# Small products cut into column halves, one half a beat, and three GpSimd tasks put in another order, in a fused attention and feed-forward layer

### Which function is being tuned?

```python
xn = layernorm(x)                                        # x: (16, 512, 128), f32
q, k, v = heads(xn @ Wq + bq), heads(xn @ Wk + bk), heads(xn @ Wv + bv)   # 16 heads of 8
output = merge(softmax(q @ k.T / sqrt(8)) @ v) @ Wo + bo
rq = heads(output @ Wrq + brq)
rk, rv = heads(past @ Wrk + brk), heads(past @ Wrv + brv)                 # past: (2, 1, 256, 128)
rctx = merge(softmax(rq @ rk.T / sqrt(8)) @ rv).mean(over the 2 past states)
gate = sigmoid(concat([output, rctx]) @ Wg + bg)
s = output * (1 - gate) + rctx * gate
h = silu(xn @ w_gate.T / 127) * (xn @ w_up.T / 127)      # 384 hidden
return x + s * silu(h @ w_down.T / 127)
```

### What does the change do?

`in_parts` makes two tasks of each small product but the transposes, "past k", "past v" and "bias", each on one half of its columns (for v: two of its four row tiles). In the ten steady pairs of slots and the odd slot behind them the halves are placed singly, so that 31 of the pair's 32 beats have a small task, against 18; in the first and last slots both halves stand in one beat (`numbered`), where the second half doesn't wait for the first to be taken out. Beside that GpSimd's list in an even slot becomes max past 1, norm own, xn, max own 0, split rq, where it was max past 1, norm own, split rq, max own 0, xn; and in five of the first and last slots "split rq" goes behind the maxima split that followed it. "v" moves from the odd slot to the end of the even one. The rest of the diff counts semaphores by halves and cuts the operands of ScalarE and VectorE to the same columns.

```diff
+COLUMN_PARTS = {"q": 2, "k": 2, "v": 2, "o": 2, "rq": 2, "gate": 2, "ffn gate": 2, "ffn up": 2, "ffn y": 2}
+
+
+def in_parts(name, i):
+    kind, _, n = name.rpartition(" ")
+    if not n.isdigit():
+        kind, n = name, 0
+    parts = COLUMN_PARTS.get(kind, 0)
+    return [(f"{kind} {int(n) * parts + p}", i) for p in range(parts)] if parts else [(name, i)]
+
+
 def odd_slot(i):
 
-    small = {0: ("xnT", i + 1), 3: ("q", i + 1), 4: ("k", i + 1), 5: ("max own 1", i), 7: ("ffn gate 0", i + 1),
-             8: ("ffn up 0", i + 1), 10: ("ffn gate 1", i + 1), 11: ("gate", i - 2), 13: ("max past 0", i - 1),
-             14: ("v", i + 1)}
+    small = {0: [("xnT", i + 1)], 1: [("q 0", i + 1)], 2: [("q 1", i + 1)], 3: [("k 0", i + 1)], 4: [("k 1", i + 1)],
+             5: [("max own 1", i)], 6: [("ffn gate 0", i + 1)], 7: [("ffn gate 1", i + 1)], 8: [("ffn up 0", i + 1)],
+             9: [("ffn up 1", i + 1)], 10: [("ffn gate 2", i + 1)], 11: [("gate 0", i - 2)], 12: [("ffn gate 3", i + 1)],
+             13: [("max past 0", i - 1)], 14: [("gate 1", i - 2)], 15: [("ffn up 2", i + 1)]}
     pool = [("max own 1", i), ("split q", i + 1), ("norm past", i - 2), ("mix", i - 2), ("split k", i + 1),
             ("max past 0", i - 1), ("gated", i - 2)]
     sync = [("keep past 3", i - 2), ("sums past 1", i - 2), ("load x", i + 2), ("turn past 1", i - 2), ("max own 1", i),
@@ -150,18 +163,20 @@
 
 def even_slot(i):
 
-    small = {0: ("ffn up 1", i + 1), 2: ("ffn gate 2", i + 1), 3: ("ffn up 2", i + 1), 5: ("max past 1", i - 1), 7: ("o", i),
-             8: ("ffn y", i + 1), 10: ("rq", i), 12: ("max own 0", i + 1)}
-    pool = [("max past 1", i - 1), ("norm own", i), ("split rq", i), ("max own 0", i + 1), ("xn", i + 2)]
+    small = {0: [("ffn up 3", i + 1)], 1: [("ffn gate 4", i + 1)], 2: [("ffn gate 5", i + 1)], 3: [("ffn up 4", i + 1)],
+             4: [("ffn up 5", i + 1)], 5: [("max past 1", i - 1)], 6: [("ffn y 0", i + 1)], 7: [("o 0", i)],
+             8: [("o 1", i)], 9: [("rq 0", i)], 10: [("rq 1", i)], 11: [("ffn y 1", i + 1)],
+             12: [("max own 0", i + 1)], 13: [("v 0", i + 1)], 14: [("v 1", i + 1)]}
+    pool = [("max past 1", i - 1), ("norm own", i), ("xn", i + 2), ("max own 0", i + 1), ("split rq", i)]
     sync = [("keep own 1", i), ("sums own", i), ("store out", i - 2), ("load late", i - 1), ("turn own", i), ("keep past 0", i - 1),
-            ("max past 1", i - 1), ("keep past 1", i - 1), ("sums past 0", i - 1), ("store g", i + 1), ("turn past 0", i - 1),
-            ("keep past 2", i - 1), ("max own 0", i + 1), ("stack rq", i)]
+            ("max past 1", i - 1), ("keep past 1", i - 1), ("sums past 0", i - 1), ("turn past 0", i - 1),
+            ("keep past 2", i - 1), ("max own 0", i + 1), ("stack rq", i), ("store g", i + 1)]
     return Slot(("past", i - 1), ("own", i + 1), small, pool, sync, {3: ("own", i), 11: ("past 0", i - 1)})
...
 def numbered(*tasks):
 
-    return {b: (name, i) for i, beats in tasks for b, name in beats.items()}
+    return {b: in_parts(name, i) for i, beats in tasks for b, name in beats.items()}
...
-             listed(("max own 1", 1), ("norm own", 0), ("xn", 3), ("split rq", 0), ("max own 0", 2)),
+             listed(("max own 1", 1), ("norm own", 0), ("xn", 3), ("max own 0", 2), ("split rq", 0)),
...
+        def part_before(name, i, beat):
+
+            k = beat.index((name, i))
+            return beat[k - 1] if k and order(beat[k - 1][0])[0] == order(name)[0] and beat[k - 1][1] == i else None
+
+        def last_part(name, i, beat):
+
+            return max(nth(other, i) for other, j in beat if order(other)[0] == order(name)[0] and j == i)
+
+        def columns_of(kind, n):
+            parts = COLUMN_PARTS.get(kind, 1)
+            width = S // parts
+            return slice(n % parts * width, (n % parts + 1) * width)
...
+                Zc = Z[:, columns]
...
-                    last = nc.tensor.matmul(Z[:], wffn[:, 0, n * 128:(n + 1) * 128], xnT[:], start=True, stop=True)
+                    last = nc.tensor.matmul(Zc, wffn[:, 0, n // 2 * 128:(n // 2 + 1) * 128], xnT[:, columns], start=True, stop=True)
                 elif kind == "ffn up":
-                    last = nc.tensor.matmul(Z[:], wffn[:, 1, n * 128:(n + 1) * 128], xnT[:], start=True, stop=True)
+                    last = nc.tensor.matmul(Zc, wffn[:, 1, n // 2 * 128:(n // 2 + 1) * 128], xnT[:, columns], start=True, stop=True)
                 elif kind == "ffn y":
                     for b in range(NB):
-                        last = nc.tensor.matmul(Z[:], wffn[:, 2, b * 128:(b + 1) * 128], hT[:, b, :],
+                        last = nc.tensor.matmul(Zc, wffn[:, 2, b * 128:(b + 1) * 128], hT[:, b, columns],
...
-                        if b in slot.small:
-                            name, i = slot.small[b]
-                            small_task(name, i, before)
+                        for name, i in slot.small.get(b, ()):
+
+                            small_task(name, i, None if before and before == part_before(name, i, slot.small[b]) else before)
                             before = (name, i)
-                        if k < 2:
-                            keep_busy(FILL if M else AFTER.get(slot.small[b][0], 0) if b in slot.small else 0)
+                        if k < 2 and b in slot.small:
+                            keep_busy(FILL if M else AFTER.get(order(slot.small[b][0][0])[0], 0))
+                        elif k < 2 and M:
+                            keep_busy(FILL)
...
-                    nc.scalar.activation(tanh_f[:], Z[:], ACT.Tanh, scale=2.0 if kind == "ffn y" else 0.5).then_inc(tanh_done[kind], 1)
+                    nc.scalar.activation(tanh_f[:, columns], Zc, ACT.Tanh, scale=2.0 if kind == "ffn y" else 0.5).then_inc(tanh_done[kind], 1)
...
-                    dve.wait_ge(filled[kind], nth(name, i))
-                    nc.vector.tensor_tensor(hT[:, n, :], tanh_f[:], Z[:], ALU.mult).then_inc(emptied[kind], 1)
+                    dve.wait_ge(filled[kind], all_parts)
+                    nc.vector.tensor_tensor(hT[:, n // 2, columns], tanh_f[:, columns], Z[:, columns], ALU.mult).then_inc(emptied[kind], 1)
```

More of the change, by code:

```diff
@@ L203, in first_slots @@
                       (2, {5: "max own 1"}), (3, {2: "xnT", 3: "q", 4: "k", 11: "v", **ffn(12, 14)})),
-             listed(("max own 1", 2), ("split q", 3), ("norm own", 1), ("split k", 3), ("split rq", 1), ("max past 0", 0)),
+             listed(("max own 1", 2), ("split q", 3), ("norm own", 1), ("split k", 3), ("max past 0", 0), ("split rq", 1)),
              listed(("keep own 1", 1), ("sums own", 1), ("turn own", 1), ("max own 1", 2), ("stack q", 3), ("stack k", 3),
@@ L209, in first_slots @@
                       (3, {2: "ffn gate 1", 3: "ffn up 1", 9: "ffn gate 2", 10: "ffn up 2"}), (1, {13: "max past 0"})),
-             listed(("max past 1", 0), ("norm own", 2), ("split rq", 2), ("max past 0", 1), ("xn", 4)),
+             listed(("max past 1", 0), ("norm own", 2), ("max past 0", 1), ("split rq", 2), ("xn", 4)),
              listed(("keep own 1", 2), ("sums own", 2), ("load late", 0), ("turn own", 2), ("keep past 0", 0), ("max past 1", 0),
@@ L245, in last_slots @@
              numbered((L - 1, {8: "o", 11: "rq"}), (L, {5: "max own 1", 7: "ffn y"}), (L - 2, {13: "max past 0"})),
-             listed(("max own 1", L), ("norm own", L - 1), ("split rq", L - 1), ("max past 0", L - 2)),
+             listed(("max own 1", L), ("norm own", L - 1), ("max past 0", L - 2), ("split rq", L - 1)),
              listed(("keep own 1", L - 1), ("sums own", L - 1), ("store out", L - 3), ("turn own", L - 1), ("max own 1", L),
@@ L251, in last_slots @@
              numbered((L, {8: "o", 11: "rq"}), (L - 1, {13: "max past 0"}), (L - 2, {5: "max past 1"})),
-             listed(("max past 1", L - 2), ("norm own", L), ("split rq", L), ("max past 0", L - 1)),
+             listed(("max past 1", L - 2), ("norm own", L), ("max past 0", L - 1), ("split rq", L)),
              listed(("keep own 1", L), ("sums own", L), ("turn own", L), ("keep past 0", L - 2), ("max past 1", L - 2),
@@ L400, in build @@
         emptied = {}
-        TIMES = {"max own": 2, "max past": 2, "ctx own": 2, "ctx past": 4, "ffn gate": NB, "ffn up": NB}
+        TIMES = COLUMN_PARTS | {"max own": 2, "max past": 2, "ffn gate": 2 * NB, "ffn up": 2 * NB}
         for n in ("past T", "past k", "past v", "bias", "xnT", "q", "k", "v", "max own", "max past", "ctx own", "ctx past",
@@ L541, in task @@
                 elif name == "store g":
-                    sp.wait_ge(emptied["ffn y"], (i + 1))
+                    sp.wait_ge(emptied["ffn y"], 2 * i + 2)
                     dst = g_d[i:i + 1]
@@ L640, in small_task @@
                 done = filled[kind]
-                first = i == 0
+                first, columns = i == 0, columns_of(kind, n)
+                Zc = Z[:, columns]
                 if kind == "past k" or kind == "past v":
@@ L663, in small_task @@
```

(81 more changed lines are left out.)

15 lines of the change are left out of this document (7 added, 8 removed).

### What does the profiler show before the change?

One profiled execution on the slowest core, in us unless ns is written; L12 is line 12 of the kernel. 1 busy time (PEld: TensorE's weight loads), 2 busy tenths in 40 slices (PEclk: granted clock), 3 DMA queues, 4 the chain that ended last, 5 costly groups with the idle time before them and its releaser, 6 DMA issues.

```text
span 1646.9 us, 26639 instructions
## 1 busy us (share of the span) xinstructions
PE 1453.0 (88%) x9200; PEld 367.0 (22%) x9200; DVE 1389.5 (84%) x2256; ACT 1249.2 (76%) x2409; POOL 620.5 (38%) x896
## 2 busy tenths in 40 slices
PE   7998998998998989899898998989899898988886
PEld 5422221221221212122121221222112122121111
DVE  7887898888888888888888888888898888888881
ACT  2476887877878778787777877778787778777886
POOL 4524304334506235252443506235262464211132
PEclk9999999999999999999999999999999999999998
DMA  6322533242324333242333423333242334212321
GB/s 133 65 51 57 106 80 79 75 93 76 86 70 93 82 82 68 81 93 70 88 83 86 87 70 88 86 82 69 77 97 71 86 83 108 61 43 69 82 65 34
DMA packets 128582, 130.00 MB, mean 79 GB/s; under 512 B 37057, under 2 KB 96577, under 8 KB 128449
## 3 DMA queue, kind: packets, MB, share of 16 engines
q1 hardware_dynamic: 128448, 128.31, 31.9%
HBM read 39.72 MB, written 34.01 MB: 45 GB/s over the span
## 4 chain that ended last, share of the span: by engine, by line
PE 59%; DVE 23%; POOL 7%; issue 4%; ACT 4%; SPq 2%; DMA 1%; POOLq 0%; ACTq 0%; DVEq 0%
PE CT L778 22%; PE MX L739 20%; DVE top_past L924 9%; DVE top_own L924 9%; PE Z L719 3%; PE Z L714 3%; ACT probs L823 2%; PE Z L716 2%; DVE tanh_f L962 2%; SPq L496 1%; DVE hT L966 1%; PE Z L711 1%; PE Z L689 1%; PE Z L707 1%; PE Z L705 1%
## 5 line engine op out<-in xcount | busy, mean ns | idle before, releaser
L823 ACT ACTIVATE probs<-SC 128x512 f32<-128x512 f32 x2024 | 1079.2, 602 | 235.4 <-PE SC L761 234.3
L924 DVE TENSOR_REDUCE top_past<-MX 128x2 f32<-128x512 f32 x1024 | 647.2, 686 | 94.0 <-PE MX L739 85.8
L924 DVE TENSOR_REDUCE top_own<-MX 128x1 f32<-128x512 f32 x1000 | 628.8, 683 | 115.1 <-PE MX L739 106.3
L739 PE MATMUL MX<-stack_k,stack_q 64*128 64x512 bf16 x1000 | 310.3, 385 | 64.0 <-DVE top_own L924 57.3
L739 PE MATMUL MX<-stack_rk,stack_rq 64*128 64x512 bf16 x960 | 299.2, 383 | 44.0 <-DVE top_past L924 33.3
L761 PE MATMUL SC<-stack_q,stack_k 64*128 64x512 bf16 x1024 | 320.0, 384 | 3.6 <-DMA stack_q<-topT_own 3.1
L761 PE MATMUL SC<-stack_rq,stack_rk 64*128 64x512 bf16 x960 | 301.0, 384 | 0.5
L778 PE MATMUL CT<-probs,past_values 128*32 128x512 f32 x2048 | 276.9, 613 | 9.8 <-ACT probs L823 5.6
L778 PE MATMUL CT<-probs,values 128*32 128x512 f32 x2048 | 273.4, 606 | 2.8
L739 PEld LDWEIGHTS MX<-stack_k,stack_q 64*128 64x128 bf16 x1000 | 67.5, 94 | 415.4 <-DVE top_own L924 354.5
L739 PEld LDWEIGHTS MX<-stack_rk,stack_rq 64*128 64x128 bf16 x960 | 62.0, 93 | 396.7 <-DVE top_past L924 354.0
(11 more groups left out here) (148 smaller groups left out, 1273.4 us busy)
## 6 DMA issues: line engine op xcount, KB each, us to landing
u_d<-U SPq DMA_DIRECT2D x92, 256.0 KB, 3.0
stack_q<-parts_q SPq DMA_DIRECT2D x128, 128.0 KB, 3.2
stack_k<-parts_k SPq DMA_DIRECT2D x128, 128.0 KB, 3.3
stack_rq<-parts_rq SPq DMA_DIRECT2D x120, 128.0 KB, 3.2
ctx_past<-u_d SPq DMA_DIRECT2D x60, 128.0 KB
inv_past<-inv_d SPq DMA_DIRECT2D x60, 128.0 KB
x_in<-x SPq DMA_DIRECT2D x16, 256.0 KB, 3.8
g_d<-g_new SPq DMA_DIRECT2D x16, 256.0 KB, 2.3
```

The lines of the kernel that those rows point to most:

```text
L739: nc.tensor.matmul((MX[BANK[n]] if wide is None else (MX + SC)[wide])[:], qs[rows, pos, st * 128:(st + 1) * 128], ks[rows, pos, :], start= ...
L823: nc.scalar.activation(probs[:, beat % PBUF, u, :], (SC[BANK[n]] if wide is None else all_banks[wide])[:], ACT.Exp, scale=SCALE).then_inc( ...
L924: nc.vector.tensor_reduce(top[kind][:, half, :, u % 2, c, st], (MX[BANK[n]] if maxima_bank(s, n) is None else (MX + SC)[maxima_bank(s, n)] ...
```

### How long did it take before?

| what | before |
|---|---|
| measured, median of 3 runs | 1649.94 us (1649.33 to 1651.76) |
| profiled execution, its own time | 1648.68 us |
| profiled execution, span | 1646.9 us |
| TensorE matmuls busy | 1453.0 us (88%), 9200 instructions |
| VectorE busy | 1389.5 us (84%), 2256 instructions |
| ScalarE busy | 1249.2 us (76%), 2409 instructions |
| GpSimd busy | 620.5 us (38%), 896 instructions |
| mean granted TensorE clock | 0.987 |

### What did the forecast say?

The prediction took the bound to move from beat to beat between TensorE (busy 88%) and VectorE (84%), neither full. From 1650 us, less 28 for order and 35 for evening out, plus 20 fixed cost, it gave 1607 us, range 1583 to 1634.

### What happened to the run time?

Change in run time: -5.4%.

The changed kernel took 1561.62 us (median of 4 runs, 1561.06 to 1562.59), the kernel before 1650.85 beside it (median of 4): the ratio is 0.946, 95% interval 0.9443 to 0.9476, or 89 us less. The forecast was 1607, a gain of 43, with 1583 as the low end.

A forecast was written before the change was run, and what follows sets the result against it.

The forecast's parts named there:

- the order on GpSimd: Maxima split put ahead of the query split on GpSimd: 28 of 31 us of TensorE's waits before maxima transposes gained.
- 35 us from evening out: In the steady pairs, halving evens the beats: some 35 of TensorE's 96.4 us of waits for maxima go.
- 20 us of fixed cost: 13 more products a pair, their weight loads and the fixed part of shorter VectorE and ScalarE operations lose 20 us.
- The feared other side: Small products wait for bank Z: 0.3 us in each of 168 feed-forward halves, 50 us; 1692 us at worst; slower 0.07.
- the forecast's line: TensorE passes, 128 columns 0.136 us, 512 columns 0.525: one of 256 takes 0.27, a half product 0.53.

### Why the kernel got 89 us faster, and why the forecast had only 43

**The main cause: the same work is spread so that each beat asks of TensorE and of VectorE about the same time.** The kernel is a row of beats in which TensorE makes four maxima tiles, four score tiles and a weighing of values, and VectorE takes the four maxima; a ring of three PSUM banks lets one engine run ahead of the other by less than a beat. Cutting the products into halves and keeping both halves in one beat (GpSimd in the new order) took 1625.2 us, one half a beat 1561.6: 63.6 us hang on the placing alone. TensorE's waits for maxima went from 110.8 to 47.0 us between these two, 63.8 us, and those for Z to be taken out by VectorE from 16.7 to 4.1. Placing also takes in that v and some feed-forward products stand in later beats than before; to move them without spreading them was not tried.

The chain shows why. Before, a beat without a product kept TensorE for 2 x 0.53 + 0.99 = 2.05 us and VectorE for 2.40 us of maxima, 2.99 with a feed-forward operation behind it; a beat with a whole product kept TensorE for 3.1. First one engine ran dry, then the other: TensorE waited 96.4 us over the span for maxima to be taken, and VectorE 193.6 us for maxima tiles. The ring of three banks did not carry that over; a longer ring was not tried. After the change the two figures are 47.0 and 114.9 us. After, the beat is 2.68 us of TensorE and 2.40 or 2.73 of VectorE, and in the steady slots 2.84 us a beat were measured against 3.09.

The Trainium skill says in "Perfetto Trace Analysis", section "Optimization Strategy", that where the most contended engine changes over time, interleaving the regimes may improve performance. The trace agrees, on the scale of single beats: 89% and 86% busy engines in the steady part (713.17 and 690.33 of 800 us) became 98% and 93% (784.07 and 745.41).

**Right: the order on GpSimd, for which the forecast had a gain of 28 us of the 31 that the waits showed.** Put into the kernel before alone, the order gave 35.5 us. A wait of TensorE for the slow neighbour of a short task (five us of query split in front of 1.1 us of maxima split) was worth what its row said; there was next to no give-back, as the waits for VectorE stayed at 98.4 us against 96.4. The 4 us above the rows are a wait of 2.4 us for the normalisation, which the new order removed too, and 3.8 us of TensorE's busy time, less what the waits for VectorE took back. That busy time went because behind five of the waits TensorE had gone on at its lower clock for some 3 us, which the forecast left out. Beside the halves the order is worth 22.6 us, for the most part since the late split there holds TensorE up by at most 1.4 us in the even slots and not 2.4.

**Wrong: the term "35 us from evening out".** This is the step that failed. The mechanism was named rightly, its size was a guess with no sum behind it: 35 of 96.4 us of waits for maxima. Spreading the halves was worth 63.6 us. Counted with the fixed cost, the forecast had 15 us for everything but the order (35 less 20), and from the order alone to the changed kernel 53.0 were measured (1614.6 to 1561.6). In that step the waits for maxima fell by 51.4 us (98.4 to 47.0), the waits for Z to be taken out by VectorE by 9.7 (13.8 to 4.1) and those for ScalarE by 9.7 (these went with cutting alone already); the forecast counted neither of the last two. The wait rows cut by stretch would have given a better size: in the middle 800 us the waits for maxima were 46.5 us before and are 8.7 after. Of what stays, 38 of 47 us lie before and behind that stretch, for the most part in the first and last slots, which keep both halves in one beat, as the forecast said.

**About right, but not by its own working: the term "20 us of fixed cost".** Cutting alone, with both halves in one beat, cost 10.6 us (1625.2 against 1614.6). TensorE's busy time rose by 4.4 us there (four passes of 256 columns 1.06 us, two of 512 1.05), and VectorE paid 0.07 us for each feed-forward operation (0.66 against 0.59). Set singly, a half product takes 0.63 us on TensorE and not the 0.53 that a straight line between longer and shorter passes gave. Where a second product follows at once it takes less: the two parts of a gate half, 256 columns each, are 0.63 and 0.43 us on the chain after. From halves together to halves apart TensorE's busy time went up by another 10.1 us, which is paid inside the 63.6. An estimate from these two figures is 10.6 + 10.1 = 20.7 us of cost, close to the 20 allowed; but the forecast's line made single halves nearly free, so that the allowance fits is luck in part. On this count evening out brought some 74 us before its cost, against 35.

The sum in measured parts, each step one run: the order -35.5, cutting +10.6, spreading -63.6, together -88.5 us; the measured change between 1650.06 and 1561.62 is -88.4. The forecast had -28 - 35 + 20 = -43.

**The feared other side did not come.** The forecast's slow case was that every product would wait for the one before to leave the single bank Z, some 0.3 us in each of 168 feed-forward halves (the steady slots have 147). In the changed kernel those waits for VectorE are about 4 us in all. A half is taken out sooner (0.33 us on VectorE in place of 0.59) and TensorE gets to the next one only after its tiles. That this is why is a reading of the chain; but shorter operations alone did not do it, since with both halves in one beat the same waits were 16.7 us.

**Which products matter.** With both halves of q, k, v, o, rq and gate together the kernel took 1584.8 us, with the feed-forward ones together 1605.5. So two thirds of the spreading's worth (43.8 of 67.0) hang on the feed-forward products, six products of 1.05 us and one of 2.77 a pair of slots that also give VectorE seven operations; the others are 7.2 of 16.3 us of product time and a third of the worth. TensorE's share of a beat is enough to make a loss, since the others give VectorE nothing. The feed-forward products lose more for each us of product (43.8 for 9.1 against 23.2 for 7.2), but whether that is VectorE's share or the one long product of 2.77 us is not shown: the two were not parted.

### To carry to other kernels

Where two engines are each 85 to 90% busy and wait for each other by turns, write down the load of each engine for each step of the schedule, and move or cut work until the steps are alike; the ring between them need then only carry small differences. Size the gain by such a table, stretch by stretch, and not by a share of the waits picked without a sum; count also the waits on the other buffers that the same unevenness makes. (No forecast here was made from such a table.) On an engine that works through a fixed list, put the short task that another engine stands waiting for ahead of the long one that is needed later; here the rows of that wait, 33.5 us, were a fair price for it (35.5 measured), with a few us more where TensorE went on at a lower clock behind the wait.

### What did the runs show of the hardware?

- VectorE's records overlap: maxima of 683 ns each by the record start 0.60 us apart on the chain (four in 2.40 us), and operations on 512 and 256 columns of PSUM take 0.59 and 0.33 us there, against 677 and 408 ns by the record. The two chain figures leave 0.07 us that does not go with the size (0.59 less twice 0.26). The Trainium skill, "VectorE: DVE Perf Modes", section "The TRN2 errata", gives 120 cycles at 0.96 GHz as the fixed part for an operation from PSUM, 125 ns; the difference of 269 ns between the two records is 256 columns at its rate (267 ns). By the records the fixed part is 144 ns (677 less 533 for 512 columns), near the 125 of the Trainium skill; for operations that follow at once the spacing on the chain decides, and there it is 0.07 us.
- A TensorE product of f32 with 256 columns took 0.63 us when it stood alone behind the tiles and 0.43 right behind another such product, as on the chain of the changed kernel (the gate's two parts):

```profile
896.71 0.63 PE Z L742 x2
897.34 0.43 PE Z L743 x2
```

So 0.2 us of a small product belong to its place and not to its size, which a straight line through two sizes (eight passes of 128 columns in 1.09 us, two of 512 in 1.05) hides. What makes the 0.2 us was not tried.

- In the kernel before, TensorE stood ten times for 2.4 us before the maxima transpose. Behind four of these waits its granted clock fell for some 3 us, behind the other six it didn't. The first two lines show the work behind one of the four, the last the same value products behind one of the six:

```profile
994.65 0.29 PE L699 MATMUL Z<-identb,top_parts_own 128*128 128x128 bf16 x1 [2.39 <-POOL top_parts_own L1076]
...
995.84 1.94 PE L778 MATMUL CT<-probs,past_values 128*32 128x512 f32 x8
...
896.68 1.06 PE L778 MATMUL CT<-probs,past_values 128*32 128x512 f32 x8
```

From 994 to 998 us the mean granted clock was 0.57, and from 698 to 700 us, behind another of the four, 0.50, the lower of the two levels (1.2 GHz); from 895 to 901 us it was 1.00. The same stretch of work, from the transpose to the tiles behind the value products, took 3.06 us (994.65 to 997.71) and 1.69 (895.98 to 897.67).
